# A two-step graph layer on one core: adjacency rows apart from the attention tiles, a block transpose by VectorE and DMA, search arithmetic on GpSimd

### What does this kernel compute?

```python
def top_p_attention(X, W1, W2, W3):
    logits = (X @ W1.T @ W2.T) @ (X @ W3.T).T            # (N, N)
    probs = softmax(logits, axis=-1)
    # a row keeps its largest entries until their sum reaches TOP_P = 0.9
    idx = argsort(-probs); sp = take_along_axis(probs, idx); cs = cumsum(sp)
    A = probs * scatter(cs - sp < TOP_P, idx)
    return A / A.sum(-1, keepdims=True)

X = relu(layernorm(x)); R = adj + eye; R = R / R.sum(-1, keepdims=True)
Z = 0; Xf = X; Xa = X
for n in range(2):
    A = top_p_attention(Xa, W1, W2, W3)
    Xf = R @ Xf
    Xa = A @ Xa
    Z = Z + Xf @ U1[n].T + Xa @ U2[n].T
out = x + layernorm(X + Z) * ln_g + ln_b
```

### Which lines change?

- The order of the work is unrolled in Python, without loops on the engines. E has three buffers, M one, and the masking of the kept entries is done in E itself.
- The adjacency products run as 512 pieces on a count of their own, some of step 2's rows ahead of its first tiles; the ring of pieces has six slots in place of four. `U1` is applied to the rows in step 1, and the projections by `U2` too, so step 2 has no post work on TensorE.
- The masked tile is no longer transposed by TensorE and copied by ScalarE. VectorE transposes its 32x32 blocks from E into M, and 32 DMAs for each tile (16 for each half) move the blocks from M to their partitions in AT.
- The arithmetic of the search and the normalisation of the output run on GpSimd.
- Step 1 has two evaluations of the threshold (step 2 still three). Each evaluation still has two ScalarE passes over the tile.
- K is held as one tensor with high and low parts stacked on the partitions, and q as two; the number of logit matmuls stays.

The core of the diff:

```diff
+            turned_to = M[:, :].rearrange("p (h a j r) -> p h j a r", h=2, a=4, j=CH)
+            def turn(G, h):                                   # VectorE
+                V.transpose(turned_to[:, h], E[G % 3][:, h * HALF:(h + 1) * HALF].rearrange(
+                    "p (j a r) -> p j a r", j=CH, a=4)).then_inc(turned, 1)
+            def turn(G, h):                                   # SyncE queue
+                sp.wait_ge(turned, 2 * G + h + 1)
+                if G > 0:
+                    sp.wait_ge(attn_read, 2 * (G - 1) + h + 1)
+                for a in range(4):
+                    for r in range(4):
+                        sp.dma_start(AT[32 * a:32 * a + 32, h * HALF:(h + 1) * HALF].rearrange(
+                                         "p (j b r) -> p j b r", j=CH, b=4)[:, :, r, :],
+                                     M[32 * r:32 * r + 32, h * HALF + a * 512:h * HALF + (a + 1) * 512].rearrange(
+                                         "p (j r) -> p j r", j=CH)).then_inc(at_in[h][G % 2], 16)
...
-                def transposes(q):                            # TensorE
-                    for b in range(8):
-                        jt = 8 * q + b
-                        last = nc.tensor.transpose(psT_all[:, b * P:(b + 1) * P],
-                                                   M[(par + 1) % 2][:, jt * P:(jt + 1) * P], ident[:])
-                    last.then_inc(block_ready, 1)
-                def evacuate(q):                              # ScalarE
-                        act.wait_ge(block_ready, 4 * (G - 1) + q + 1)
-                        nc.scalar.copy(AT[:, q * 1024:(q + 1) * 1024], psT_all).then_inc(at_ready, 1)
...
+            def body(n, b):                                   # GpSimd
+                if tile(b):
+                    fractions(n, b, LAST)
+                    update(n, b, LAST)
+                if n == 1 and tile(b + 1):
+                    fractions(n, b + 1, MID)
+                    update(n, b + 1, MID)
+                if n == 1 and tile(b - 2):
+                    normalise(b - 2)
+                if tile(b + 2):
+                    fractions(n, b + 2, FIRST)
+                    update(n, b + 2, FIRST)
...
+            def body(n, b):                                   # TensorE
+                if tile(b + 2):
+                    logits(n, b + 2, 2)
+                    logits(n, b + 2, 3)
+                adjacency(j, a[0])
+                adjacency(j + a[0], a[1])
+                if n == 0 and has_event(b - 1):
+                    project(b - 1)
+                if tile(b - 1):
+                    attention(n, b - 1, 0)
+                if tile(b + 3):
+                    logits(n, b + 3, 0)
+                    logits(n, b + 3, 1)
+                if tile(b - 1):
+                    attention(n, b - 1, 1)
+                adjacency(j + a[0] + a[1], a[2])
+                if n == 0 and has_event(b):
+                    turn_posts(b)
+                adjacency(j + a[0] + a[1] + a[2], a[3])
...
+            def body(n, b):                                   # VectorE, in this order
+                if tile(b - 1):
+                    turn(G - 1, 0)
+                if tile(b + 2):
+                    take_logits(n, b + 2, 0)
+                    take_logits(n, b + 2, 1)
+                if tile(b - 1):
+                    turn(G - 1, 1)
+                if tile(b + 2):
+                    take_logits(n, b + 2, 2)
+                    take_logits(n, b + 2, 3)
+                if tile(b):
+                    v.wait_ge(at_in[0][(G - 1) % 2], 256 * ((G - 1) // 2 + 1))
+                    v.wait_ge(thr_ready, G + 1)
+                    list_below(G, 0)
+                    segments(0, SEGS // 2)
+                if tile(b + 2):
+                    guess(n, b + 2)
+                if tile(b):
+                    v.wait_ge(at_in[1][(G - 1) % 2], 256 * ((G - 1) // 2 + 1))
+                    list_below(G, 1)
+                    above(G)
+                    segments(SEGS // 2, SEGS)
+                    rounds()
+                    smallest_kept(p)
+                    keep(G, ekeep, 0)
+                    keep(G, ekeep, 1)
```

More of the change, by code:

```diff
@@ L33 @@
 NEWTON = 3
+FIRST, MID, LAST = range(3)
 GUESS = [(0.00537, 3.47), (0.526, 4096.0)]
+MARGIN = [18.0, 16.0]
+RELAX = [(0.82, None, 0.95), (0.82, 0.82, 0.82)]
 def quantile_of(p):
@@ L61, in adj_preln_kernel @@
     W = D + 1
-    assert 3 * NEWTON == 2 * ROUNDS - 1
-    assert D == 256 and A == 64 and NT == 32 and STEPS == 2 and NLC == 4
+    HALF = N // 2
+    CH = NT // 2
+    ZR = 8
+    assert D == 256 and A == 64 and NT == 32 and NLC == 4
     with ExitStack() as ctx:
@@ L73, in scratch @@
             return nc.dram_tensor(name, shape, dt, kind="Internal").ap()
[L76 to L79, removed]
+        q_s = scratch("q_s", (STEPS, NT, P, 2, P))
+        k_s = scratch("k_s", (NT, P, P))
+        v_s = scratch("v_s", (NT, P, D))
         z_s = scratch("z_s", (NT, P, D))
         XA = sb("XA", [P, NT, W])
[L83 to L87, removed]
+        XB = sb("XB", [P, NT, D])
+        K2 = sb("K2", [P, N], F32R)
+        E = [sb(f"E{i}", [P, N]) for i in range(3)]
+        M = sb("M", [P, N])
         AT = sb("AT", [P, N])
@@ L110, in adj_preln_kernel, with four @@
         flag_b = sb("flag_b", [P, 32])
[L112 to L128, removed]
+        def four(name, w=1):
+            t = sb(name, [P, 4, w])
+            return [t[:, i, :] for i in range(4)]
+        cmin = four("cmin", NLC)
+        negmax = four("negmax")
+        total = four("total")
+        target = four("target")
+        rtotal = four("rtotal")
+        thr = four("thr")
+        rsum = four("rsum")
+        ssum = four("ssum")
+        frac = four("frac", 4)
+        power = four("power", 4)
+        spread = four("spread")
+        kept = [four("kept0"), four("kept1")]
+        al = four("al")
         small = sb("small", [P, 32])
-        (cnt, gm, dz0, dz1, dd, hh, tt, below, below2, top8, estar, bad, tie, openr, take, res, gab, ylim,
-         al0, al1, rs, one, pbias, anext, restie) = [small[:, i:i + 1] for i in range(25)]
+        (gm, dd, hh, tt, below, below2, top8, estar, ekeep, bad, tie, openr, take, res, gab, ylim,
+         al0, one, anext, restie) = [small[:, i:i + 1] for i in range(20)]
+        pbias = [small[:, 20 + i:21 + i] for i in range(2)]
         anyf = small[:, 28:32]
-        dz = small[:, 2:4]
+        walk = sb("walk", [P, 8])
+        w_count, w_mass, w_z0, w_z1, w_step, w_few = [walk[:, i:i + 1] for i in range(6)]
+        w_z = walk[:, 2:4]
+        slope = sb("slope", [P, 2])
+        rs = sb("rs", [P, NT])
         mv = sb("mv", [P, NT, 2])
@@ L175, in adj_preln_kernel @@
         guess_ready = sem("guess_ready")
[L176 to L181, removed]
+        sums_ready = [sem(f"sums_ready{i}") for i in range(3)]
+        fracs_ready = [sem(f"fracs_ready{i}") for i in range(3)]
+        powers_ready = [sem(f"powers_ready{i}") for i in range(3)]
+        step_ready = [sem(f"step_ready{i}") for i in range(2)]
+        thr_ready = sem("thr_ready")
+        turned = sem("turned")
+        al_ready = sem("al_ready")
+        attn_read = sem("attn_read")
         adj_used = sem("adj_used")
@@ L214, in group, with tile, places, row @@
             return slice(g * GR * P, (g + 1) * GR * P)
[L216 to L232, removed]
+        FIRST_BODY, LAST_BODY = -3, NT + 1
+        def tile(t):
+            return 0 <= t < NT
+        def places(n, b):
+            if n == 0:
+                if b < -2 or b == NT + 1:
+                    return (0, 0, 0, 0)
+                if b == -2:
+                    return (0, 0, 2, 2)
+                if b < NT - 2:
+                    return (2, 2, 2, 2)
+                if b == NT - 2:
+                    return (2, 2, 0, 0)
+                if b == NT - 1:
+                    return (0, 0, 2, 2)
+                return (2, 2, 0, 0)
+            if b == -3:
+                return (4, 0, 0, 0)
+            if b <= 0:
+                return (0, 4, 2, 2)
+            if b < NT - 4:
+                return (2, 2, 2, 2)
+            if b == NT - 4:
+                return (2, 2, 0, 0)
+            return (0, 0, 0, 0)
+        first_piece = {}
+        row_of = {}
+        count = 0
+        for n in range(STEPS):
+            for b in range(FIRST_BODY, LAST_BODY + 1):
+                first_piece[n, b] = count
+                at_row_end = count + sum(places(n, b)[:2])
+                if sum(places(n, b)[:2]) and at_row_end % NPC == 0:
+                    row_of[n, b] = at_row_end // NPC - 1
+                count += sum(places(n, b))
+        PIECES = count
+        assert PIECES == 2 * NT * NPC and len(row_of) == 2 * NT
+        def row(n, b):
+            return row_of.get((n, b))
+        def event(b):
+            return b + 1
+        def has_event(b):
+            return -1 <= b <= NT
+        def tiles_before(b):
+            return min(max(b - 1, 0), NT)
```

(188 more changed lines are left out.)

762 lines of the change are left out of this document (315 added, 447 removed).

### What did one profiled run look like?

The page is one execution under the profiler, slowest core; times in us unless marked ns, Lnnn a source line. Parts: engine busy times, 40 slices in busy tenths (PEclk is TensorE's granted clock), DMA queues, the critical chain, the costliest instruction groups (busy, mean ns, idle before and its releaser), DMA issues.

```text
span 3050.0 us, 43916 instructions
## 1 busy us (share of the span) xinstructions
PE 2575.2 (84%) x12548; PEld 2188.3 (72%) x12548; DVE 2302.3 (75%) x8120; ACT 2112.5 (69%) x1617; POOL 69.2 (2%) x102
## 2 busy tenths in 40 slices
PE   5299999999999999999549999896896989696968
PEld 3178787887787887788448777775785777575757
DVE  5578777787777877775278877778778788878883
ACT  3778777878777777774377777774775777575751
POOL 0000000000000000000000000000000000000000
PEclk8599999999999999999779999998998999898989
DMA  3022211222211222213311221211221121111111
GB/s 95 15 64 67 67 59 56 66 69 66 67 58 56 68 70 63 67 60 115 101 33 52 66 68 53 66 51 36 66 62 40 59 62 52 50 51 52 57 48 51
DMA packets 137266, 184.66 MB, mean 61 GB/s; under 512 B 14400, under 2 KB 69504, under 8 KB 136960
## 3 DMA queue, kind: packets, MB, share of 16 engines
q1 hardware_dynamic: 136960, 181.95, 19.9%
HBM read 160.92 MB, written 20.97 MB: 60 GB/s over the span
## 4 chain that ended last, share of the span: by engine, by line
PE 31%; DVE 29%; issue 20%; ACT 11%; DVEq 8%; DMA 0%; ACTq 0%; POOL 0%; SPq 0%; POOLq 0%
PE psA L450 14%; PE psR L421 7%; ACT sink L536 7%; DVEq L604 7%; DVE cand L745 4%; PE psT L438 3%; DVE M L833 3%; ACT sink L541 3%; DVE E L934 3%; PE psL L388 2%; PE psL L389 2%; DVE order L755 2%; DVE M L735 2%; DVE E L880 1%; DVE cand L760 1%
## 5 line engine op out<-in xcount | busy, mean ns | idle before, releaser
L450 PE MATMUL psA<-XA,AT 128*128 128x256 f32 x4096 | 936.0, 384 | 0.2 <-ACT AT L552 0.2
L450 PEld LDWEIGHTS psA<-XA,AT 128*128 128x128 f32 x4096 | 784.0, 193 | 114.6 <-ACT AT L552 0.6
L536 ACT ACTIVATE sink<-E,thr 128x4096 uint8<-128x4096 f32 x192 | 712.1, 3709 | 129.8 <-DVE thr L726 68.3
L541 ACT ACTIVATE sink<-E,thr 128x4096 uint8<-128x4096 f32 x192 | 712.1, 3709 | 13.9
L421 PE MATMUL psR<-XF,adj 128*128 128x257 f32 x2048 | 475.4, 382 | 0.0
L421 PE MATMUL psR<-XA,adj 128*128 128x257 f32 x2048 | 474.2, 381 | 0.0
L388 PE MATMUL psL<-KH,qt 128*128 128x512 f32 x512 | 233.7, 456 | 266.0 <-DVE E L934 241.5
L934 DVE TENSOR_SCALAR_CACHE_REDUCE E<-psL 128x1024 f32<-128x1024 f32 x256 | 309.2, 1219 | 172.4 <-PE psL L389 88.2
L421 PEld LDWEIGHTS psR<-XF,adj 128*128 128x128 f32 x2048 | 385.1, 192 | 53.9
L421 PEld LDWEIGHTS psR<-XA,adj 128*128 128x128 f32 x2048 | 380.8, 191 | 51.3
L438 PE MATMUL psT<-ident,M 128*128 128x128 f32 x2048 | 278.4, 281 | 134.8 <-ACT AT L552 134.8
(11 more groups left out here) (155 smaller groups left out, 1955.0 us busy)
## 6 DMA issues: line engine op xcount, KB each, us to landing
adj<-adj_dram SPq DMA_DIRECT2D x512, 256.0 KB, 2.9
XF<-x_dram SPq DMA_DIRECT2D x4, 1024.0 KB, 9.5
qt<-q_s SPq DMA_DIRECT2D x64, 64.0 KB, 2.0
xa_s<-xa_t SPq DMA_DIRECT2D x32, 128.0 KB, 2.9
z_s<-z_t SPq DMA_DIRECT2D x32, 128.0 KB, 1.7
XA<-xa_s SPq DMA_DIRECT2D x1, 4096.0 KB, 14.7
x_t<-x_dram SPq DMA_DIRECT2D x32, 128.0 KB, 2.1
z_t<-z_s SPq DMA_DIRECT2D x32, 128.0 KB, 2.2
```

What stands on the lines that cost most here:

```text
L450: last = nc.tensor.matmul(psA[:, 0:D], AT[:, jt * P:(jt + 1) * P], XA[:, jt, 0:D], start=(jt == 0), stop=(jt == NT - 1))
L536: nc.scalar.activation(sink[:], E[p][:], ACT.Relu, bias=thr[p], scale=-1.0, accum_out=rsum[p])
L541: nc.scalar.activation(sink[:], E[p][:], ACT.Sign, bias=thr[p], scale=-1.0, accum_out=ssum[p]).then_inc(sums_ready, 1)
```

### How fast was the old version?

| What | Value |
|---|---|
| Time, median of 3 runs | 3050.53 us (3046.42 to 3050.71) |
| The profiled execution: time, span | 3051.82 us, 3050.0 us |
| TensorE busy (matmul) | 2575.2 us, 84% |
| VectorE busy | 2302.3 us, 75% |
| ScalarE busy | 2112.5 us, 69% |
| GpSimd busy | 69.2 us, 2% |
| DMA | 184.66 MB in 137266 packets, 19.9% of 16 engines |
| Chain that ended last | PE 31%, DVE 29%, issue 20%, ACT 11%, DVEq 8% |
| VectorE lines 687 to 730 (search arithmetic), busy | about 388 us (the sum of 14 groups) |
| First 80 us | PE busy 47.9 us, DVE 45.3 us: normalisation, first K and Q |

### What was predicted before the run?

TensorE was taken to bound the kernel before, the loop through the DMA moves after: 64 passes of 42 us are 2690 us, with 80 us start and 30 us tail 2800 us, 8 in 10 between 2620 and 3160 us.

### Faster or slower?

The edit cost 11.6% of the run time.

| What | Before | After |
|---|---|---|
| Time, median | 3050.19 us (3046.42 to 3050.71) | 3402.82 us (3401.79 to 3406.41) |
| Ratio to before | 1 | 1.1161, 95% interval 1.1142 to 1.1181 |
| Span of the profiled execution | 3050.0 us | 3400.0 us |
| TensorE, VectorE, ScalarE, GpSimd busy | 2575.2, 2302.3, 2112.5, 69.2 us | 2421.4, 2364.3, 1601.4, 1029.9 us |
| DMA packets | 137266 | 1216983 |

The account below looks back on a forecast made before the run.

Parts of the forecast that it names:

- That the moves set the pass: Loop of a pass through single buffer M: transpose 2.4, issues 19, landing 2, VectorE's second half about 18, 41 to 42 us.
- What an issue costs: Moves from M to AT: 32 DMA issues a tile at about 0.59 us each, 19 us on one queue.
- its danger that 512 packets might lengthen it to 0.9 us: Issue of the moves: at 0.9 us each, or packets 35 ns, the pass becomes 50 us or more, 3300 us.
- The packets were sized at 22 ns of an engine: Moves' 16384 packets of 128 bytes a tile: at most 23 us a tile on 16 engines, beside the issues.
- The sum "64 x 42, with 80 us of start and 30 us of tail": Whole kernel: 64 passes of 42 us make 2690 us, with start and tail 2800 us.
- 64 sum passes of ScalarE less: ScalarE loses its copies and 64 of 384 sum passes of 3.7 us, so it isn't the bound.
- Against 45 us a pass before: Whole kernel: the forecast set its new pass of 42 us against 45 us in the kernel before.
- Less work for TensorE, VectorE about even: Engines' work: TensorE falls from 2575 to some 2270 us busy, VectorE stays near 2250 us, each 35 us a tile.

### Why was the prediction wrong?

Two causes make the kernel slower. The larger is the search of step 1, which lost one of its three evaluations of the threshold. With two, the threshold misses in six of step 1's 32 tiles, and each of these repeats listing, sorting and masking on VectorE while nearly all else stands: from one tile to the next (a pass) it takes 80 to 82 us in place of 44. With the search of step 1 put back alone (its third evaluation, margin and relaxation) the kernel took 3199.4 us in place of 3402.8, and no long pass was left in step 1. Whether the number of evaluations or the two constants cause the misses was not separated.

The other is the way through DMA. The 32 moves of a tile take 21.8 us to issue on one queue, and VectorE waits for them, because it lists the next tile into the same buffer M that they read. Without the moves in step 2 its undisturbed passes fell from 44.7 to 35.9 us and the kernel took 3110.9 us. In step 1 the same waits stand in the trace, but no run took the moves out there. The two causes lie in different steps, so their savings should add: by estimate 3403 - 203 - 292 = 2908 us with both, under the 3050 us of the kernel before. No run had both.

**That the moves set the pass: right.** The prediction built a pass out of a transpose, 32 issues, the landing and VectorE's second half, 42 us in all. The trace shows this loop: 2.3 + 21.8 + 1.5 + 19.1 = 44.7 us. Its terms were a little small, the issues most of all: 19 us were forecast from an issue of 0.59 us, 0.68 us was measured. 63 passes at 2.5 us more make about 160 us of the 600 us between forecast and measurement.

**What an issue costs: half right.** The forecast took a time for each instruction, and named as its danger that 512 packets might lengthen it to 0.9 us. The number of packets matters little: with 32 packets in place of 512 an issue took 0.66 us, with 1024 packets 0.73 us. With half as many instructions for the same packets in step 2 alone, the kernel took 3133.8 us. The packets were sized at 22 ns of an engine and took 11.5 ns; that made no difference, because they run beside the issues.

**The sum "64 x 42, with 80 us of start and 30 us of tail": wrong, and this is the step that failed.** It holds only passes in which the search succeeds at once. The trace after has six long passes in step 1, 6 x 36.6 = 220 us more than undisturbed ones, a seventh in step 2 (37 us), three for tied entries (21 us each, 64 us) and a change of step of 129 us, 85 us more than a pass. These are some 405 us, and only the 220 are new: the kernel before had a long pass of its own in step 2 (72.0 us), four of 63 to 64 us and a change of step of 122.7 us, and the forecast left them out too. Fill and drain, with the pass in which the pipeline empties, took 40 us more than the sum had for them. 160 + 405 + 40 gives the 600 us. That step 1 has two evaluations was counted only as 64 sum passes of ScalarE less. ScalarE was not the bound, so this saving was worth nothing; what fewer evaluations do to the search's hit rate was not asked at all. The kernel before has a branch for misses, and the count of its listing (130 for 64 tiles of two halves) says that only one tile in 64 took it: with three evaluations the misses are rare, and the forecast had no ground to let them stay so with two. Without this miss the forecast would still have been wrong: with the search put back the kernel took 3199.4 us, slower than before.

**"Against 45 us a pass before": wrong.** This was the span divided by the passes, with the slow tiles and the change of step in it. An undisturbed pass before took 41.6 us in step 1 and 43.3 us in step 2. The forecast of 42 us was bare of all that, so two different things were compared, and nearly the whole forecast gain came from that: a loop of 42 us is next to no gain over 41.6 and 43.3, and at 44.4 and 44.7 us it is a loss, 31 x 2.76 = 86 us in step 1.

**Less work for TensorE, VectorE about even: right in direction, and of no use as built.** TensorE is busy for 2421 us, more than the 2270 forecast but 154 us less than before. VectorE is busy for 2364 us, 62 more than before and 114 more than forecast; with the search of step 1 put back it is 2202 us, so the repeated searches are what made it more. Without the wait for the moves, the same work passes in 35.9 us in step 2, against 43.3 us before. So the rest of the rewrite makes step 2 fit to be 7.4 us a pass shorter, and the moves take 8.8 us back. The search arithmetic on GpSimd, 1030 us busy with the normalisation, did not set the pass: the waits of VectorE's listing for it sum to 16.3 us, and a third evaluation in step 1, with more of this arithmetic, left the undisturbed pass there at 44.5 us.

### What carries over to other kernels?

Where work is done only when a search misses, its count in the trace is part of the price of every change to that search: here a saved evaluation lay in idle time and was worth nothing, and a miss stalled nearly the whole pipeline. Compare a forecast pass with an undisturbed pass of the kernel before, read from the distances between one instruction's starts, and not with the span divided by the number of passes. When a matrix is moved in blocks, count the DMA instructions on the queue first and the packets second, and look at who waits for the buffer that they read. When an engine's small operations are moved to GpSimd, look at what VectorE runs beside them (see below).

### What did the runs show of the hardware?

- The issue of a DMA within SBUF took 0.66 us with 32 packets of 2 KB, 0.68 us with 512 packets of 128 bytes and 0.73 us with 1024 of them. In these runs of issues the queue's time went mostly by the number of instructions; 1024 packets in 0.73 us just filled the 16 engines.
- A packet of 128 bytes from SBUF to SBUF took 11.4 to 11.5 ns of an engine by the share and the count, 11.6 ns by the packets' own durations. The Trainium skill, page "DMA: Bandwidth & Descriptors", section "Why small descriptors are slow (HBM only)", says that transfers within SBUF don't suffer the penalty of small packets. The trace agrees only in part: such packets did not set the pass, the instruction did, but by the byte they were slower. With large packets in step 2, those of 2 KB took 126.6 ns each on average (960 of them, 2709 to 2730 us), which is 16.2 bytes a nanosecond against 11.0.
- VectorE's transposes of 32x32 blocks of 128x2048 float32 took 2.31 us, with the blocks written in another order than read; a multiply with a comparison over the same shape took 2.35 us.
- GpSimd's operations on 128x1 data, 1958 in the trace after, took 0.10 to 0.40 us each, but for 103 that took over 1 us (line 472 takes 0.27 us as a rule and 2.31 us in both passes looked at). Every one of the 103 ran beside a large VectorE operation and ended 0.04 to 0.26 us after it: 97 beside the listing or the masking of a half tile (lines 885 and 969, 2.35 us, each of which reads two inputs from SBUF), the other 6 beside operations of the branch for ties. In one of the two passes, for instance, the operation of 2.31 us began at 1058.55 us and the masking beside it at 1058.37 us. Of 367 that began well inside a VectorE transpose (line 1061) or a reading of the logits from PSUM (line 1068), none took over 0.4 us. So the trace shows GpSimd's small operations held until such a VectorE operation ends. It did not set the pass here, and no run varied it.
